# A graph layer and a mixture of experts: features multiplied by the first weights before the graph, counts as the stationary operand, expert weights split ahead of time

**Profiler page.** One profiled execution on the slowest core, in us unless ns is written; L12 is line 12 of the kernel. 1 busy time (PEld: TensorE's weight loads), 2 busy tenths in 40 slices (PEclk: granted clock), 3 DMA queues, 4 the chain that ended last, 5 costly groups with the idle time before them and its releaser, 6 DMA issues. The chain is left out here.

```text
span 1236.4 us, 22200 instructions
## 1 busy us (share of the span) xinstructions
PE 993.4 (80%) x8386; PEld 768.4 (62%) x8386; DVE 664.0 (54%) x1663; ACT 397.1 (32%) x767; POOL 271.6 (22%) x283
## 2 busy tenths in 40 slices
PE   4147999999965899999999898868686249999950
PEld 4136999999962444579999554434354137777730
DVE  6896888888830222331000034565556757777736
ACT  0063777777740000002220014323334313333310
POOL 0260000000000000000000012444555546565620
PEclk9997999999997999999999997888877679999985
DMA  7611444444443333356664334344331412222236
GB/s 238 225 71 62 157 158 158 158 159 157 160 146 120 120 120 120 115 168 228 245 245 156 122 121 132 119 142 124 106 97 52 155 53 83 84 84 83 82 115 232
DMA packets 93527, 169.15 MB, mean 137 GB/s; under 512 B 6409, under 2 KB 70673, under 8 KB 93163
## 3 DMA queue, kind: packets, MB, share of 16 engines
q1 hardware_dynamic: 77365, 132.18, 31.0%
q0 software_dynamic: 11104, 30.56, 7.9%
q10 hardware_dynamic: 4950, 4.93, 1.4%
HBM read 103.05 MB, written 67.92 MB: 138 GB/s over the span
## 5 line engine op out<-in xcount | busy, mean ns | idle before, releaser
L922 PE MATMUL ps<-blocks,ef 125*128 125x512 f16 (+2 forms) x1400 | 295.6, 375 | 26.0 <-DMA blocks<-counts_dst_side 25.3
L922 PEld LDWEIGHTS ps<-blocks,ef 125*128 125x128 f16 x1400 | 143.6, 103 | 173.8 <-issue 51.7
L892 PE MATMUL ps<-region 128*125 128x256 f16 x1250 | 166.4, 274 | 0.0
L846 PE MATMUL ps<-region 128*125 128x256 f16 x1250 | 136.6, 273 | 0.0
L846 PEld LDWEIGHTS ps<-region 128*125 128x125 f16 x1250 | 136.5, 137 | 0.1
L599 POOL DMA_DIRECT2D stage<-L_ffn_W x16 | 12.4, 774 | 557.0 <-ACT stage L677 552.8
L892 PEld LDWEIGHTS ps<-region 128*125 128x125 f16 x1250 | 133.9, 138 | 0.0
L656 ACT ACTIVATE region<-ps 128x500 f16<-128x500 f32 (+1 forms) x175 | 95.2, 544 | 116.1 <-PE ps L824 113.0
L824 PE MATMUL ps<-blocks 128*128 128x125 f16 x1250 | 104.6, 225 | 22.5 <-DVE blocks L1129 22.4
L1127 DVE TENSOR_TENSOR blocks<-edge_cols,region 128x1000 f16<-128x1000 f16 (+1 forms) x175 | 109.7, 627 | 21.5 <-PE ps L824 21.4
L1129 DVE TENSOR_TENSOR blocks<-edge_cols,iota_h 128x1024 f16<-128x1024 f16 (+1 forms) x175 | 111.6, 638 | 0.0
(11 more groups left out here) (232 smaller groups left out, 1303.9 us busy)
## 6 DMA issues: line engine op xcount, KB each, us to landing
ounts_src_side_then_rows<-region SPq DMA_DIRECT2D x25, 800.0 KB, 7.8
region<-ounts_src_side_then_rows SPq DMA_DIRECT2D x25, 800.0 KB, 5.5
counts_dst_side<-region SPq DMA_DIRECT2D x25, 781.2 KB
blocks<-counts_dst_side SPq DMA_DIRECT2D x10, 1625.0 KB
blocks<-counts_dst_side SPq DMA_DIRECT2D x10, 1500.0 KB
stage<-L_ffn_W SPq DMA_DIRECT2D x16, 512.0 KB, 4.0
stage<-L_ffn_W POOLq DMA_DIRECT2D x16, 512.0 KB, 5.7
ounts_src_side_then_rows<-region SPq DMA_DIRECT2D x1, 6400.0 KB, 18.7
```

Of the source, the lines that this page charges most:

```text
L846: ins = e.matmul(ps[0:SROWS, bank, 0:D], counts[:, a, :], feat[:, a, part * D:(part + 1) * D], start=a == 0 and part == 0, stop=a == NT - ...
L892: ins = e.matmul(ps[0:SROWS, 4 + s % 2, 0:D], counts[:, a, :], feat[:, a, part * D:(part + 1) * D], start=a == 0 and part == 0, stop=a == ...
L922: ins = e.matmul(ps[:, 2 * (n % 2) + fb, 0:w], ef[0:SROWS, s, part * D + fb * P:part * D + (fb + 1) * P], blocks[0:SROWS, h % 3, s - s0, 0 ...
```

**Starting point.**

| what | value |
| --- | --- |
| time of the profiled execution, its span | 1238.19 us, 1236.4 us |
| busy: TensorE, VectorE, ScalarE, GpSimd | 993.4, 664.0, 397.1, 271.6 us |
| 0 to 90 us: TensorE, VectorE busy | 29.96, 71.46 us |
| 150 to 350 us (strips): TensorE, VectorE, ScalarE busy | 200.0, 166.5, 142.1 us |
| 700 to 800 us: TensorE, VectorE busy, granted clock | 89.42, 37.24 us, 0.88 |
| 800 to 900 us: TensorE, VectorE busy, granted clock | 73.99, 58.56 us, 0.80 |

**Computes.**

```python
def conv(x, src, he, W, b):                       # N = 3125 nodes and hyperedges, D = 256
    xw = x @ W.T
    edge = b_inv[:, None] * segment_sum(xw[src], he)      # b_inv = 1 / degree of the hyperedge
    return d_inv[:, None] * segment_sum(edge[he], src) + b
h = layernorm(x)
u = prelu(conv(h, src, dst, gW1, gb1))
u = prelu(conv(u, src, dst, gW2, gb2) + h)
x = x + u
y = layernorm(x)
cw = top-2 of softmax(y @ gate_w + gate_b)         # 8 experts
for each expert k:  out += cw[:, k] * (gelu(y @ W1[k] + b1[k]) @ W2[k] + b2[k])    # 256 -> 512 -> 256
return x + out
```

**Patch.** Each normalised row tile is turned and multiplied by the first weights before the graph, six tiles ahead of the edge decoding and the others between the quads of strip 0. The features carry a column of ones, so that a hyperedge's degree comes out as column 256 of its sum, and a node's as column 256 of the first layer's second product, which now has the counts as the stationary operand and gives nodes by features. The expert weights' norms are taken during the strips; their halves are made by ScalarE and VectorE during the first layer's second product, stored in DRAM, and loaded during the second layer's. There, gate and logits of a block come one block later than before.

```diff
@@ vector: before the strips, and in strip 0
+            vector_graph_weights(e, v, settle)
+            vector_rows(e, 0, EARLY)                      # EARLY = 6
             vector_codes(e, v, settle)
             for s in range(NS):
-                if s == 2:
-                    vector_graph_weights(e, v, settle)
...
                     if s == 0:
-                        ...  e.tensor_scalar(hbuf[:, a % 4, :], xt[:, a, :], rstd_s[:, a:a + 1], nmr_s[:, a:a + 1], ALU.mult, ALU.add).then_inc(s_hbuf, 1)
+                        vector_rows(e, *ROW_SHARES[qi])
+        def vector_rows(e, a0, a1):
+            for a in range(a0, a1):
+                e.wait_ge(s_feat_high, a + 1)
+                e.tensor_tensor(feat[:, a, LOW:LOW + D], ps[:, 5 + a % 2, 0:D], feat[:, a, 0:D], ALU.subtract).then_inc(s_feat, 1)
@@ scalar
+        def scalar_rows(e, a0, a1):
+            for a in range(a0, a1):
...
+                e.activation(hbuf[:, a % 2, :], xt[:, a, :], ACT.Identity, bias=nmr_s[:, a:a + 1], scale=rstd_s[:, a:a + 1]).then_inc(s_xn, 1)
+                e.wait_ge(s_xturned, a + 1)
...
+                e.activation(ycol[:, a % 2, :], ps[:, 4, 0:D], ACT.Copy).then_inc(s_xcol, 1)
+                if a >= a0 + 1:
+                    scalar_feature(e, a - 1)
+            if a1 > a0:
+                scalar_feature(e, a1 - 1)
+        def scalar_feature(e, a):
+            e.wait_ge(s_xprod, a + 1)
+            e.activation(feat[:, a, 0:D], ps[:, 5 + a % 2, 0:D], ACT.Copy).then_inc(s_feat_high, 1)
@@ tensor, between the quads of strip 0
+            for a in range(a0, a1):
+                e.wait_ge(s_xn, a + 1)
...
+                for fb in range(FB):
+                    ins = e.transpose(ps[:, 4, fb * P:(fb + 1) * P], hbuf[:, a % 2, fb * P:(fb + 1) * P], ident_f[:, :])
+                ins.then_inc(s_xturned, 1)
+                if a >= a0 + 1:
+                    product(a - 1)        # 2 float32 matmuls of 256 columns with gw1T
@@ degrees
-                for a in range(NT * i // n, NT * (i + 1) // n):
-                    ins = e.matmul(ps[:, 6, a:a + 1], strips[0:SROWS, 2 + s % 2, a * P:(a + 1) * P], ones_h[0:SROWS, :], ...
-            e.wait_ge(s_turned_out, len(TGROUPS) * (s + 1))
-            e.tensor_reduce(inv, degj[0:SROWS, s % 2, :], AX.X, ALU.add).then_inc(s_degj, 1)
+            e.wait_ge(s_p1, s + 1)
+            e.tensor_scalar(inv, ps[0:SROWS, 4 + s % 2, D:D + 1], 1.0, None, ALU.max).then_inc(s_degrees, 1)
@@ first layer's second product
+                    for k in range(bn):
+                        for s in range(s0, s1):
+                            for at, n in ((0, D + 1), (LOW, D)):
+                                ins = e.matmul(ps[:, node_bank(b0 + k), 0:n], blocks[0:SROWS, h % 3, s - s0, k * P:(k + 1) * P], ef[0:SROWS, s, at:at + n], ...
@@ expert weights: halves in the first layer (scalar, vector, pool), loads in the second (pool)
+                e.activation(split[:, i % 2, 0:2 * H], stage[:, i % 2, :], ACT.Copy, scale=(sW2 if i % 2 else sW1)[:, 0:1]).then_inc(s_split_high, 1)
+                    e.scalar_tensor_tensor(out=split[:, i % 2, 2 * H:4 * H], in0=stage[:, i % 2, :], scalar=(sW2 if i % 2 else sW1)[:, 0:1], in1=split[:, i % 2, 0:2 * H], ...
+                e.dma_start(split_dram[i], split[:, i % 2, :]).then_inc(s_split_stored[i % 2], 16)
+        def pool_parts(e, bi):
+            for i in range(4 * bi, min(4 * bi + 4, 2 * NE)):
+                e.dma_start(region[:, i * 4 * H:(i + 1) * 4 * H], split_dram[i]).then_inc(s_parts, 16)
@@ second layer's second product: order on TensorE
+                        if s == 2 and bi >= 2:
+                            tensor_logits(e, bi - 2)
                         if s == 4 and bi >= 1:
-                            tensor_weights(e, layer, bi - 1, wT)
-                            if s == 9 and bi >= 2:
-                                tensor_ranks(e, bi - 2)
-                            if s == 19 and bi >= 1:
-                                tensor_logits(e, bi - 1)
+                            tensor_weights(e, bi - 1)
+                        if s == 17 and bi >= 2:
+                            tensor_ranks(e, bi - 2)
```

More of the change, by code:

```diff
@@ L88, in gnn_moe_kernel @@
         region = sb("region", [P, NE * EW], F16)
[L89 to L93, removed]
+        LOW, FROW = D + 2, 2 * D + 2
+        feat = region[:, 0:NT * FROW].rearrange("p (a c) -> p a c", c=FROW)
+        strips = region[:, NT * FROW:NT * FROW + 4 * NPAD].rearrange("p (k n) -> p k n", k=4)
+        SPARE = NT * FROW + 4 * NPAD
+        ef = sb("ef", [P, NS, FROW], F16)
         blocks = sb("blocks", [P, 3, 13, 512], F16)
@@ L283, in gnn_moe_kernel @@
         s_stage_used, s_parts = sig("stage_used"), sig("expert_parts")
+        s_split_high, s_split = sig("weights_high"), sig("weights_rest")
+        s_split_stored = [sig(f"weights_stored_{b}") for b in range(2)]
         s_b1, s_b1_norm, s_norm_sums, s_norms_summed, s_norm_roots, s_scales = [sig(n) for n in (
@@ L308, in gnn_moe_kernel @@
         TILES = [(b0, b0 + bn) for b0, bn in BLOCKS]
+        EARLY = 6
+        ROW_SHARES = [(EARLY + (NT - EARLY) * q // NQ, EARLY + (NT - EARLY) * (q + 1) // NQ) for q in range(NQ)]
         QUAD_BANKS = (0, 1, 7)
@@ L321, in gnn_moe_kernel @@
                              *[(f"{what}_{k}", 1) for k in range(len(TGROUPS)) for what in ("turn", "turned")], ("store_turned", 16), ("p1", 1),
-                             ("degree", 1), ("bound", 1), ("inverse", 1), ("high", 1), ("rest", 1), ("source", 1), ("source_sum", 1)]:
+                             ("degree", 1), ("bound", 1), ("inverse", 1), ("high", 1), ("rest", 1)]:
                 g_at[s, name] = clock
                 clock += by
-        for name in ("source_bound", "source_inverse"):
-            g_at[name] = clock
-            clock += 1
         G_END = clock
@@ L398, in general_tensor @@
                     for part in range(2):
-                        ins = e.matmul(ps[0:SROWS, 7, 0:D], g_src_side[:, a, :], feat[:, a, part * D:(part + 1) * D],
+                        ins = e.matmul(ps[0:SROWS, 7, 0:D], g_src_side[:, a, :], feat[:, a, part * LOW:part * LOW + D],
                                        start=a == 0 and part == 0, stop=a == NT - 1 and part == 1)
[L401 to L404, removed]
                 ins.then_inc(s_general, 1)
@@ L557, in pool_program @@
                                      in_offset=bass.IndirectOffsetOnAxis(ap=start_u[0:125, t:t + 1], axis=0)).then_inc(s_gathered, 16)
[L558 to L561, removed]
+            for i in range(2 * NE):
+                if i >= 2:
+                    e.wait_ge(s_stage_used, i - 1)
+                pool_stage(e, i, s_stage)
             unless_covered(e, general_pool)
             e.wait_ge(s_stage_used, 2 * NE)
+            e.wait_ge(s_rows_zeroed, 16)
             for i in range(2):
-                pool_stage(e, i)
+                pool_stage(e, i, s_restage)
+            for i in range(2 * NE):
+                e.wait_ge(s_split, i + 1)
+                e.dma_start(split_dram[i], split[:, i % 2, :]).then_inc(s_split_stored[i % 2], 16)
+                if i + 2 < 2 * NE:
+                    pool_stage(e, i + 2, s_restage)
+            for b in range(2):
+                e.wait_ge(s_split_stored[b], 16 * NE)
+            e.wait_ge(s_p1, 2 * NS)
             for bi in range(NB):
+                if bi >= 2:
+                    pool_parts(e, bi - 2)
                 if bi >= 1:
@@ L658, in scalar_program @@
                     if s == 0:
-                        for a in range(NT * qi // NQ, NT * (qi + 1) // NQ):
-                            e.wait_ge(s_norm, 1)
-                            e.activation(feat[:, a, 0:D], xt[:, a, :], ACT.Identity, bias=nmr_s[:, a:a + 1], scale=rstd_s[:, a:a + 1]).then_inc(s_feat_high, 1)
+                        scalar_rows(e, *ROW_SHARES[qi])
                     if s >= 1 and qi < len(TGROUPS):
@@ L671, in scalar_program @@
             unless_covered(e, general_scalar)
-            for bi in range(NB):
-                scalar_block(e, 0, bi)
+            for i in range(2 * NE):
+                e.wait_ge(s_restage[i % 2], 16 * (i // 2 + 1))
+                if i >= 2:
+                    e.wait_ge(s_split_stored[i % 2], 16 * (i // 2))
+                else:
+                    e.wait_ge(s_scales, 1)
+                    e.wait_ge(s_onehot, NS * NQ)
+                e.activation(split[:, i % 2, 0:2 * H], stage[:, i % 2, :], ACT.Copy, scale=(sW2 if i % 2 else sW1)[:, 0:1]).then_inc(s_split_high, 1)
             for s in range(NS):
-                if s < 2 * NE:
-                    e.wait_ge(s_stage[s % 2], 16 * (s // 2 + 1))
-                    e.activation(stage[:, s % 2, :], stage[:, s % 2, :], ACT.Square, accum_out=sumsq[:, s:s + 1]).then_inc(s_stage_used, 1)
                 if s == 0:
@@ L711, in scalar_program, with scalar_norms @@
```

(201 more changed lines are left out.)

199 lines of the change are left out of this document (78 added, 121 removed).

**Estimate beforehand.** VectorE was taken to bound the first strip, TensorE the later strips, mutual waits the second layer's product. 1238.7 + 50 - 10 - 27 - 52 = about 1200 us, between 1165 and 1232.

**After the run.** Change in run time: +2.2%.

The change made the kernel slower: 1264.95 us (median of 4, 1260.14 to 1268.48) against 1237.76 us (median of 4), a ratio of 1.0218 with a 95% interval of 1.0181 to 1.0254. The profiled execution took 1265.26 us, with a span of 1263.4 us.

A forecast was written before the change was run, and what follows sets the result against it.

The forecast's parts named there:

- The step that failed: First layer's second product: 1,250 matmuls at 0.109 us plus a short tail take some 143 us, -27 us.
- The chain of rows: Start and first strip: 2.5 us a tile; decoding about 17 us later, first strip about 70 us instead of 24.5.
- The gain in the other strips: Strips behind the first: graph weights out of strip 2 give back 13 us, degree products gone over 24 strips -10 us.
- The gain in the second layer: 691 to 983 us: fewer waits for exponentials and ahead of the weight products; falls to about 240 us, -52 us.
- The forecast's own way to the other side: Row chain at half TensorE's clock costs 90 us, VectorE's gate chain leaves 25 us of second-layer gain: 1267 us; slower 0.12.

**Why the prediction was wrong.**

About 1200 us was forecast and 1264.95 us was measured, against 1237.76 us before.

The main cause is the first layer's second product, which waits for its stored counts: it was to become 27 us shorter and became 26.6 us longer, and these 54 us are more than the 27 us by which the kernel got slower. The step that failed was to price it by TensorE alone: with the products by the first weights gone, 1,250 matmuls were to take 143 us instead of 171, and the stage took 197.8 us. The loads of the counts are on 125 partitions; in the kernel before they kept a constant third of the DMA engines busy (share 0.34) and brought 120 GB/s, at which the 20.0 MB of one layer need 167 us. Before the change this was hidden, since TensorE, with the weight products, needed about as long (165.9 us with faster loads), and waited only 25.3 us for these loads, 21.9 us of it at the start. The change took work off TensorE, which was not the only limit, and put some 14 loads and 14 stores of 512 KB of expert weights beside the counts' loads: TensorE then waited ten times for counts, 59.6 us in all. With each of these loads cut into 112 and 13 partitions and nothing else touched, the stage took 143.3 us and the kernel 1185.9 us, 4.3% less than the kernel before. With the traffic of the expert pieces kept out of the stage, it took 163.0 us: 34.8 us of the excess came from that traffic, 19.7 us from the loads' own rate.

The waits show only part of the excess. Behind the first load they come to 36.5 us for counts and 2.6 us for VectorE, while TensorE's matmuls were busy for 156.7 us instead of 140.7, at a granted clock of 0.90 instead of 0.99 with the loads cut: a TensorE that waited again and again ran part of the stage at the lower of its two levels (1.2 and 2.4 GHz).

By the Trainium skill, "DMA: Bandwidth & Descriptors", section "Why a DMA increments its semaphore by 16 and not by 1", a DMA is spread over the largest number of engines, at most 16, that divides the size of both sides' slowest dimension. For 125 that gives 5 of 16, an estimate of 0.31 by that page, and for the 112 of the cut loads 16. The trace agrees: a share of 0.34 uncut, and of 0.89 to 0.91 with the loads cut, in the 14 us ahead of the product; which engines these were, it does not show. The Trainium skill, same page, section "Rules for kernel authors", advises against two transfers to disjoint halves of the partitions, because both halves use all 16 engines anyway; for loads on 125 partitions the measurement decides otherwise, 248 GB/s in all against 182 in that stage.

The chain of rows through ScalarE, TensorE and VectorE was seen as the cost of the change, and as serial, but it was sized at 62 us and measured 81.5: 21.6 us ahead of the first strip and 59.9 us in it. A tile took 3.35 us, not 2.5. TensorE, 51 us busy in 84 and waiting at every handoff, was granted 0.54 over the strip, so for most of it the lower of its two levels, and one product of 256 float32 columns took 1.91 us, where the forecast had taken about 1 us. With filler matmuls in the waits the granted clock was 0.95, the higher level nearly throughout, the product took 1.03 us, a tile 2.27 us, the strip 63.4 us, and the kernel 1242.51 us. The start and the strip then came to 55 us more than before the change, below the 62 forecast: the clock makes up the whole miss of this term. Without the chain, the first weights left out, the kernel took 1192.59 us, so the chain carries through to the end.

The gain in the other strips, degrees from a column of ones and graph weights out of strip 2, was forecast at 23 us and measured at 22.9; no run separates its two parts, so the agreement of the sum does not confirm either. The gain in the second layer was forecast at 52 us and measured at 64.5 (291.8 to 227.3 us): the wait ahead of the weight products fell from 28.4 us to 0.0, and VectorE's wait for the exponentials from 41.8 us (47.2 with the smaller blocks) to 2.0. The two waits went as forecast, though VectorE's wait for the logits rose from 23.4 to 52.2 us; what each is worth, no run shows. The loads of the counts counted here too, which the forecast had left out: cutting them alone took 13 us off this stretch in the kernel before.

The forecast's own way to the other side, 1267 us, has nearly the measured time, but that is a coincidence: it put the chain at 90 us at half clock and left the second layer only 25 us of its gain. The half clock was real, at 81.5 us, while the second layer gave all of its gain and more. What took its place, the limit of the loads, was nowhere in the forecast. It could have been read from the trace of before: 20.0 MB at a rate that stays at 120 GB/s fill 167 of the stage's 171.2 us, even if almost nobody waits for them.

The change itself is not at fault in all: with the loads cut in the kernel before as well (1211.13 us), the change takes 25 us off instead of adding 27.

**What to carry to other kernels.**

Before work is taken off an engine in a stage, divide the bytes that the stage loads by the rate at which they moved in the trace. Where that comes close to the stage's length, as 167 of 171.2 us here, little is gained, however few waits the trace shows (8 us here, to 163.0 us without the added traffic), and more traffic there can cost directly (35 us here). The length of the issuing queue's row is no such sign: with the loads cut it is still 136.98 us of a stage of 143.3 us that the loads no longer limit, because it holds the waits for free buffers. A steady DMA share well below 1 without a gap is a hint that the transfers use only some of the engines, and the partition count is the first thing to look at. A chain of handoffs is priced with durations of a TensorE that mostly waits (1.91 us for a product here), not with those of a busy one (1.03 us).

**What the runs showed of the hardware that was not expected.**

Loads on 125 partitions moved 120 GB/s at a DMA share of 0.34; cut into 112 and 13 partitions they came at 243 to 246 GB/s at a share of 0.89 to 0.91, in the 14 us ahead of the product, with TensorE all but idle. Matmuls whose results nobody reads, put into the waits of the chain, made the kernel 22 us faster. One row is left unexplained: from 40 to 70 us the changed kernel's granted clock reads 1.00, while one product took 1.91 us there (at 57.44 us), as long as later at 0.54.
